# DMA transposes of the normalised x tiles in an attention and expert block

### What is the reference?

```
x: 4 x 2048 x 2048 (batch, tokens, features), float32
h   = layernorm(x)
Q, K, V = split(h @ W_in.T + b_in);  rope on the first half of Q's and K's features
A   = sum over tokens of (K / |K|) * V                 # one vector for each batch
x   = x + (A * Q) @ W_out.T + b_out + h
g   = layernorm(x)
out = x + sum over the top 2 of 8 experts of gate * (g @ expert_w[e] + expert_b[e])
```

### What was edited?

Tiles 4 to 15 are no longer transposed by TensorE and evicted by ScalarE: SyncE issues one DMA transpose for each, from xln in SBUF to xlnT in SBUF, on the queue that also loads x and the rotation tables. Chunks 1 to 3 wait for the transfers of their last two tiles (tiles alternate between two semaphores), and ScalarE waits for the transfer of tile t-2 before it writes tile t into the same buffer. The function `table` loads the two rotation tables of a chunk, 512 KB each; `turn` is new.

```diff
--- before.py
+++ after.py
@@ -231,6 +231,7 @@
         self.d_fx = sem("d_fx")
         self.d_fy = [sem(f"d_fy{i}") for i in range(NG)]
         self.d_eb = [sem(f"d_eb{i}") for i in range(2)]
+        self.d_tp = [sem(f"d_tp{i}") for i in range(2)]
         self.d_bc = sem("d_bc")
         self.d_bo = sem("d_bo")
         self.d_cst = sem("d_cst")
@@ -266,6 +267,10 @@
         if t < 8:
             return self.d_x[t - 5], 32
         return self.d_x[(t - 9) % 3], 16 * ((t - 9) // 3 + 3)
+
+    def turned(self, t):
+
+        return self.d_tp[t % 2], 16 * ((t - 4) // 2 + 1)
 
     def wbuf(self, i, c):
         return self.ring[:, RS * i:RS * i + ND * WC[c] * 2].bitcast(BF16)
@@ -342,11 +347,13 @@
         for t in range(4):
             transpose_tile(t)
         for c in range(4):
-            te.wait_ge(S("tre"), 8 * (c + 1))
+            if c == 0:
+                te.wait_ge(S("tre"), 8)
+            else:
+                te.wait_ge(*self.turned(4 * c + 2))
+                te.wait_ge(*self.turned(4 * c + 3))
             for j in range(8):
                 proj(k_group(j, c), j, c)
-                if j % 2 == 1 and c < 3:
-                    transpose_tile(4 * (c + 1) + j // 2)
 
         for j in range(8, 16):
             for c in range(4):
@@ -532,8 +539,10 @@
 
         def apply(t):
             s.wait_ge(S("nm"), t + 1)
-            if t >= 2:
+            if 2 <= t < 6:
                 s.wait_ge(S("tr"), 2 * (t - 1))
+            if t >= 6:
+                s.wait_ge(*self.turned(t - 2))
             s.activation(out=self.xln[t % 2][:, :], in_=self.xs[self.x_slot(t)][:, :], func=AF.Identity,
                          scale=sm["rstd"][:, t:t + 1], bias=sm["negm"][:, t:t + 1]).then_inc(S("xln"), 1)
 
@@ -575,8 +584,6 @@
                     if t < 15:
                         root(t + 1)
                 k_out(j, c)
-                if j % 2 == 1 and c < 3:
-                    untranspose(4 * (c + 1) + j // 2)
 
         def square(n):
 
@@ -1252,13 +1259,22 @@
             s.dma_start(out=self.tcos[k][:, :, :], in_=self.cosT[c]).then_inc(self.d_tab[k], 16)
             s.dma_start(out=self.tsin[k][:, :, :], in_=self.sinT[c]).then_inc(self.d_tab[k], 16)
 
+        def turn(t):
+            s.wait_ge(S("xln"), t + 1)
+            s.dma_start_transpose(out=self.xlnT[t // NTO][:, :, t % NTO * 128:(t % NTO + 1) * 128],
+                                  in_=self.xln[t % 2][:, :]).then_inc(self.turned(t)[0], 16)
+
         for t in range(NTA):
             if t == 4:
                 s.wait_ge(S("xln"), 1)
             if 5 <= t < 9:
                 s.wait_ge(S("xln"), t - 4)
+            if 9 <= t <= 12:
+                turn(t - 5)
             if 9 <= t < 12:
                 s.wait_ge(S("xln"), t - 3)
+            if t >= 12:
+                turn(t - 4)
             if t >= 12:
                 s.wait_ge(S("xln"), t - 2)
             s.dma_start(out=self.xs[self.x_slot(t)][:, :],
@@ -1272,8 +1288,11 @@
             if t == 11:
                 s.wait_ge(S("rope"), 4)
                 table(2)
+        turn(12)
         s.wait_ge(S("rope"), 8)
         table(3)
+        for t in range(13, NTA):
+            turn(t)
 
         s.wait_ge(S("add"), 16)
         s.wait_ge(S("rope"), 16)
```

### Where does the old version spend its time?

One profiled execution on the slowest core, in us unless ns is written; L12 is line 12 of the kernel. 1 busy time (PEld: TensorE's weight loads), 2 busy tenths in 40 slices (PEclk: granted clock), 3 DMA queues, 4 the chain that ended last, 5 costly groups with the idle time before them and its releaser, 6 DMA issues.

```text
span 1224.6 us, 17575 instructions; the slowest of 8 cores (1210.0 to 1224.6 us)
## 1 busy us (share of the span) xinstructions
PE 1082.8 (88%) x5893; PEld 550.9 (45%) x5963; DVE 401.6 (33%) x862; ACT 304.1 (25%) x360; POOL 235.2 (19%) x290
## 2 busy tenths in 40 slices
PE   2989999999999999999899996598999699599693
PEld 1444444444444444444344443455655354255362
DVE  5455322332844444441026666311100001000023
ACT  5556415442000000012124442233311111111120
POOL 2000101000011010001100000455443343343342
PEclk9999999999999999999999998699999799799897
DMA  9997999999999999998979996989799989998997
GB/s 247 254 235 150 146 127 148 127 123 142 144 123 143 123 142 128 133 166 140 127 213 210 230 191 228 330 184 220 247 231 275 311 182 247 305 196 229 297 342 263
DMA packets 59313, 244.84 MB, mean 200 GB/s; under 512 B 11758, under 2 KB 22158, under 8 KB 50400
## 3 DMA queue, kind: packets, MB, share of 16 engines
q0 software_dynamic: 30272, 131.48, 66.2%
q1 hardware_dynamic: 24928, 75.53, 19.3%
q10 hardware_dynamic: 4032, 36.70, 9.0%
HBM read 358.24 MB, written 83.62 MB: 361 GB/s over the span
## 4 chain that ended last, share of the span: by engine, by line
PE 59%; DMA 28%; issue 4%; ACT 2%; DVE 2%; POOL 2%; another core or an unknown queue 1%; DVEq 1%; SPq 0%; ACTq 0%; POOLq 0%
PE ps L336 42%; DMA yd<-stg,dst 15%; PE ps L384 7%; PE ps L503 4%; DMA wr<-w_k 3%; DMA xg<-x2d,idx 2%; PE ptr L503 2%; DMA wr<-w_q 2%; DMA ring<-e_wb 2%; DMA ring<-e_wb,wid 2%; DMA xs<-x_all 1%; PE ptr L466 1%; ACT stg L675 1%; PE psm L503 1%
## 5 line engine op out<-in xcount | busy, mean ns | idle before, releaser
L336 PE MATMUL ps<-xlnT,wr 128*128 128x512 bf16 x2504 | 559.3, 382 | 19.3 <-ACT xlnT L550 8.0
L336 PEld LDWEIGHTS ps<-xlnT,wr 128*128 128x128 bf16 x2560 | 251.3, 99 | 322.7 <-issue 29.6
L503 PE MATMUL ps<-ring,xg 128*128 x1264 | 238.6, 342 | 18.2 <-DMA ring<-e_w,wid 9.3
L503 PEld LDWEIGHTS ps<-ring,xg 128*128 128x128 bf16 x1264 | 124.2, 99 | 116.1 <-issue 27.4
L1232 POOL DMA_INDIRECT yd<-stg,dst x115 | 119.7, 1041 | 243.1 <-ACT stg L675 214.0
L384 PE MATMUL ps<-wo,yT 128*128 128x512 bf16 x498 | 113.2, 381 | 2.0 <-ACT yT L621 1.2
L503 PE MATMUL ptr<-ring,xg 128*128 x384 | 74.9, 351 | 22.2 <-DMA ring<-e_w,wid 18.0
L675 ACT ACTIVATE stg<-ps,gs 128x416 f32<-128x416 f32 (+1 forms) x79 | 46.8, 600 | 186.9 <-DMA yd<-stg,dst 149.3
L1087 DVE TENSOR_TENSOR xc<-xc,y 128x832 f32<-128x832 f32 x10 | 10.3, 1025 | 245.8 <-DMA y<-yd 174.7
L805 DVE SCALAR_TENSOR_TENSOR pb<-ps,bcol,kT 128x512 bf16<-128x512 f32 x64 | 47.9, 750 | 110.6 <-PE ps L336 110.6
L384 PEld LDWEIGHTS ps<-wo,yT 128*128 128x128 bf16 x512 | 49.0, 98 | 57.9 <-issue 2.8
(11 more groups left out here) (180 smaller groups left out, 705.3 us busy)
## 6 DMA issues: line engine op xcount, KB each, us to landing
e_wb<-e_w POOLq DMA_DIRECT2D x36, 832.0 KB, 36.3
ring<-e_wb ACTq DMA_DIRECT2D x16, 1664.0 KB
xs<-x_all SPq DMA_DIRECT2D x16, 1024.0 KB, 14.6
y<-yd SPq DMA_DIRECT2D x20, 416.0 KB
wr<-w_k POOLq DMA_DIRECT2D x16, 512.0 KB, 34.7
wr<-w_v POOLq DMA_DIRECT2D x16, 512.0 KB, 27.0
wo<-w_o POOLq DMA_DIRECT2D x4, 2048.0 KB, 57.7
wr<-w_q POOLq DMA_DIRECT2D x16, 512.0 KB, 31.8
```

Source lines behind the costliest of these rows:

```text
L336: mm = te.matmul(ps[:, :], self.wr[w_buf(seq)][:, dc, :], xh[:, dc, lo:lo + CH], start=(dc == 0), stop=(dc == ND - 1))
L503: te.matmul(ps[:, 0:W], self.xg[j][:, dc * 128:(dc + 1) * 128], self.ring[:, bass.ds(v - self.RB, W * 2)].bitcast(BF16), start=(dc == 0), ...
```

### How fast was the old version?

| | |
|---|---|
| median time of 3 runs | 1237.1 us (1224.98 to 1368.29) |
| profiled execution | 1226.13 us, its span 1224.6 us |
| TensorE busy over the span | 1082.8 us, 88% |
| VectorE, ScalarE busy | 401.6 us, 304.1 us |
| TensorE busy from 100 to 140 us | 35.79 of 40 us |
| TensorE busy from 140 to 180 us | 39.64 of 40 us |
| mean rate of the DMA engines | 200 GB/s |

### What happened to the run time?

Change in run time: +6.5%.

| | before | after |
|---|---|---|
| median of 10 runs | 1233.29 us | 1312.53 us |
| lowest | 1224.98 us | 1304.76 us |
| ratio, 95% interval | | 1.0646, 1.0597 to 1.0695 |
| profiled execution | 1226.13 us, span 1224.6 us | 1335.55 us, span 1334.0 us |
| chunk 1, 2, 3 of K start at | 73.28, 106.72, 140.15 us | 103.24, 145.91, 219.31 us |

The change makes the kernel slower by 79.2 us. The ratios leave out runs in which the cores of one die were held to a lower clock; the profiled execution after is such a run, and the 23 us by which it is above the median fall behind the experts' first matmul, as up to there its distance from the kernel before is 79.5 us.

A forecast was written before the change was run, and what follows sets the result against it. TensorE was taken to set the pace in the K stage, though not full. Savings of 21 us against costs of 53 gave +32: 1237 + 32 = 1269, less a little slack, so 1266 us, range 1230 to 1320.

The forecast's parts named there:

- What the change saves on TensorE: K stage, TensorE: 12 of 16 tiles' transposes and the eviction waits at three chunk boundaries go, together 21 us.
- The term of 15.2: K stage, TensorE: the transposes of 12 of 16 tiles go, 12/16 of 20.3 us = 15.2 us.
- The stall before chunk 1: TensorE idle before chunk 1: tile 7's transpose queues behind an x load, two table loads and chunk 0's rotation, 22 us.
- The stall before chunk 2: TensorE idle before chunk 2: the last tile's transpose sits behind an x load that takes 14.6 us to land, 18 us.
- The stall before chunk 3: TensorE idle before chunk 3 until its last tile is turned by DMA, with no x load left ahead, 8 us.
- ScalarE's wait for an xln buffer: K stage: ScalarE waits for an xln buffer that DMA still reads, 5 us more on top of the stalls.
- What passes to the end: V stage behind K is full of matmuls, so most of the +32 us reaches the end, less a little slack.
- The strongest way to the other side: K stage: transposes take about 3 us each between loads' packets; three such stalls leave 12 us of gain, 1225 us.

### Why was the prediction wrong?

The direction was right (slower) and so was the place; the size was not: 1266 us in a range to 1320 was forecast, +32 us, and the kernel took 1312.5, +79.2.

- **What the change saves on TensorE.** Forecast were 21 us: 15.2 of transposes and 6 of waits for evictions. The three waits for DMA of 92.8 us moved chunk 3 by only 79.2, so 13.6 us were saved. The term of 15.2 was 12/16 of all transposes, but the four tiles that stay on TensorE took 1.9 us each and the twelve others 1.06 us, 12.7 us together. Some 5 us more went to TensorE's clock, which no term of the sum had: the granted clock was 0.64 and 0.51 in the two stretches of 40 us in which TensorE sat idle, 0.84 and 0.88 in those of chunks 1 and 2, and the first group of these chunks took 6.5 and 5.7 us until its eviction began, where later groups follow one another every 3.46 us. Chunk 3's first group lost another 3 us.
- **The stall before chunk 1.** The mechanism held in part. Forecast were 22 us, since the last tile stands behind x and table loads on its own queue; 37.0 were measured. With each transpose placed ahead of one or more loads in SyncE's order the wait was 20.0 us, so some 17 of the 37 are position on that queue. With the casts of expert weights held back and the order as it was, it was 31.2 us, so some 6 us are a cast that stood beside tile 7's transpose. What was missed is that a transpose also holds SyncE for most of the time until it lands: 23.7 of 28.3 us for tile 4, against 0.5 us for a load of twice its size. So tile 4's delay was passed on to tiles 5 to 7 and to the loads behind them.
- **The stall before chunk 2.** 18 us forecast, 12.1 measured: the load of x issued just ahead of its last tile's transpose landed in 6.1 us, where 14.6 had been assumed. This term was too large.
- **The stall before chunk 3.** This is the step that failed: "with no x load left ahead, 8" us, and 43.7 were measured. The sum looked only at the queue on which the transposes stand. Tile 13's transpose took 51.1 us to land, and ScalarE had to wait for it before it could normalise tile 15. With nine casts held back until the transposes had landed, it took 5.4 us, and the wait before chunk 3 was 3.4 us.
- **ScalarE's wait for an xln buffer.** Forecast as 5 us on top; it is 60.8 us in the trace, 39.4 of it one wait before the last tile. It isn't an addition but part of the three stalls: the tile that it delays is the one that the chunk waits for.
- **What passes to the end.** Forecast: most of it. Measured: all, 79.2 us at chunk 3, 80.0 at the start of V, 79.5 at the experts.
- **The strongest way to the other side** took 3 us for a transpose. The shortest landed 4.3 us after its issue, the median 8.2, the longest 51.1. A transpose's own pace was not the trouble: once the casts were through, from 211 to 213 us, the transposes moved 277 GB/s. The Trainium skill, "DMA: Bandwidth & Descriptors", section "Latency and other measured facts", has 261 GB/s for DMA transposes with a non-contiguous middle dimension, and the trace comes near it.

The main cause is thus that the transposes' packets of 256 bytes take turns, one for one, with the long packets of other queues, above all with the casts of expert weights. In one profiled execution of each kernel, the change starts V 79.9 us later (median of the cores). With the casts kept away from the transposes in both kernels it starts V only 28.2 us later: some 52 us are the casts. The kernel's time agrees: on cores 4 to 7, which kept full clock, the change costs about 28 us with the casts held back. With the transposes earlier in their queue's order as well, 17.2 us are left; with the old order and tiles 4 to 7, whose transposes meet the x and weight loads of the start, back on TensorE, 3.5 us. Holding the casts back is no remedy: alone, in the kernel before, it cost 28 us, as K's later weights then stand behind them.

Not settled: how much of the remaining 20 us before chunk 1 is GpSimd's weight loads; no run took them away from there. The trace shows only that they share the engines with tile 4's transpose, 217 packets to 214 from 60 to 65 us. Open is also why 11 us that the new order gained at the start of V, with the casts held back, were not in the kernel's time.

### What carries over to other kernels?

- Two queues share the DMA engines packet for packet: 192 to 192, and, with packets a quarter as long on one side, 742 to 741 in the same 10 us. Cutting the long packets gave the other queue four times the packets but gained just 3 us of the wait, as the short side had more packets to send than the long side.
- TensorE's granted clock fell to 0.64 and 0.51 in the stretches in which it sat idle, and was 0.94 from 220 to 260 us, right behind the long wait: 175 matmuls in 40 busy us there, 188 from 260 to 300 us at 1.00.
